# A constant row added in the PSUM bank by VectorE instead of by a matmul, in three batches of four

**Trace summary.** How to read it: one execution, slowest core, us unless ns; L and a number is a source line. 1 busy time by engine, 2 the same in 40 slices (tenths; PEclk the granted TensorE clock), 3 DMA queues, 4 the chain that set the end, 5 groups by cost and what they waited for, 6 DMA issues and landing times.

```text
span 1037.2 us, 13451 instructions
## 1 busy us (share of the span) xinstructions
PE 999.1 (96%) x4556; PEld 799.6 (77%) x4556; DVE 788.6 (76%) x1467; ACT 591.1 (57%) x972; POOL 465.6 (45%) x439
## 2 busy tenths in 40 slices
PE   6999999999999999999999999999999999999987
PEld 2566777888888888888888888888888787777775
DVE  5577568695877778796876869687677869689887
ACT  2323558656646566574656566565656666845732
POOL 0000332461808254271816346071735445575686
PEclk9999999999999999999999999999999999999999
DMA  8637445614334251442424051353414024343111
GB/s 312 255 132 256 172 182 195 251 32 150 125 122 163 87 201 59 167 190 112 162 111 174 31 227 58 144 232 122 164 50 183 26 108 141 125 180 123 62 51 72
DMA packets 47348, 147.99 MB, mean 143 GB/s; under 512 B 4632, under 2 KB 4632, under 8 KB 37552
## 3 DMA queue, kind: packets, MB, share of 16 engines
q1 hardware_dynamic: 47280, 147.14, 38.3%
HBM read 90.46 MB, written 56.66 MB: 142 GB/s over the span
## 4 chain that ended last, share of the span: by engine, by line
PE 75%; DVE 11%; issue 5%; ACT 4%; DMA 4%; POOL 2%; SPq 0%; ACTq 0%; DVEq 0%; POOLq 0%
PE kvq_ps L373 40%; PE o_ps L373 24%; PE ta_ps L386 3%; DMA xa<-x 3%; PE o_ps L485 2%; PE tx_ps L464 2%; PE ta_ps L373 2%; DVE st6a L1338 1%; DVE amax L1474 1%; DVE h L1467 1%; DVE y L1493 1%; PE o_ps L454 1%; DVE hu_lo L1425 1%; ACT xr L744 1%; ACT xr L741 1%
## 5 line engine op out<-in xcount | busy, mean ns | idle before, releaser
L373 PE MATMUL kvq_ps<-hu_hi,w_hi 128*128 128x512 f32 x512 | 204.8, 400 | 6.7 <-DVE ek L1377 4.8
L373 PE MATMUL kvq_ps<-hu_lo,w_hi 128*128 128x512 f32 x512 | 201.0, 393 | 0.0
L373 PE MATMUL kvq_ps<-hu_hi,w_lo 128*128 128x512 f32 x512 | 200.7, 392 | 0.0
L1122 POOL TENSOR_TENSOR g<-g,rows 128x512 f32<-128x512 f32 x52 | 69.8, 1351 | 260.7 <-ACT g L781 260.7
L373 PEld LDWEIGHTS kvq_ps<-hu_hi,w_hi 128*128 128x128 f32 x512 | 96.8, 189 | 30.5 <-DVE ek L1377 6.5
L1136 POOL TENSOR_TENSOR h<-h,rows 128x512 f32<-128x512 f32 x64 | 98.2, 1537 | 38.5 <-ACT h L790 38.5
L1140 POOL TENSOR_TENSOR h<-y,s 128x512 f32<-128x512 fp8e4 x64 | 83.5, 1304 | 66.0 <-DVE y L1493 66.0
L373 PEld LDWEIGHTS kvq_ps<-hu_lo,w_hi 128*128 128x128 f32 x512 | 96.8, 189 | 20.8
L373 PEld LDWEIGHTS kvq_ps<-hu_hi,w_lo 128*128 128x128 f32 x512 | 96.9, 189 | 19.1
L373 PE MATMUL o_ps<-wd_hi,xd_hi 128*128 128x512 f32 x256 | 103.2, 403 | 0.6 <-DVE xd_lo L1501 0.4
L373 PE MATMUL kvq_ps<-hq_hi,w_hi 128*128 128x512 f32 x256 | 101.7, 397 | 1.9 <-DVE xr L1400 1.9
(11 more groups left out here) (172 smaller groups left out, 2294.6 us busy)
## 6 DMA issues: line engine op xcount, KB each, us to landing
xa<-x SPq DMA_DIRECT2D x16, 1024.0 KB, 6.7
h_spill<-hu_hi SPq DMA_DIRECT2D x16, 1024.0 KB, 7.6
h_spill<-hu_lo SPq DMA_DIRECT2D x16, 1024.0 KB, 9.8
hq_hi<-h_spill SPq DMA_DIRECT2D x16, 1024.0 KB, 4.9
hq_lo<-h_spill SPq DMA_DIRECT2D x16, 1024.0 KB, 7.0
misc<-x SPq DMA_DIRECT2D x64, 256.0 KB, 2.6
out<-g SPq DMA_DIRECT2D x52, 256.0 KB, 2.0
rows<-mod_rows SPq DMA_DIRECT2D x16, 256.0 KB, 3.6
```

Of the source, the lines that this page charges most:

```text
L373: last = pe.matmul(psum, a, b, start=start and m == 0, stop=stop and m == len(parts) - 1)
L1122: nc.gpsimd.tensor_tensor(gt(b)[:, t, :], gt(b)[:, t, :], rows[:, GA, :], ALU.mult).then_inc(gg_ok, 1)
```

**Timings so far.**

| what | value |
|---|---|
| time, median of 3 runs | 1037.98 us (1037.11 to 1039.18) |
| profiled execution | 1039.01 us, span in the profile 1037.2 us |
| TensorE (PE) | busy 999.1 us (96%), 4556 matmuls |
| VectorE (DVE) | busy 788.6 us (76%) |
| ScalarE (ACT) | busy 591.1 us (57%) |
| GpSimd (POOL) | busy 465.6 us (45%) |
| chain that ended last | PE 75%, DVE 11%, issue 5%, ACT 4%, DMA 4%, POOL 2% |

**Reference program.**

```python
h = _layernorm(x) * (1 + ca) + sa
Q = fmap(h @ Wq + bq); K = fmap(h @ Wk + bk); value = h @ Wv + bv     # fmap(t) = elu(t) + 1
KV = sum(K * value, axis=1); Ksum = sum(K, axis=1)
V = Q * KV * 1.0 / (Q * Ksum + 1e-06)
x = x + ga * gelu(V @ Wo + bo)
h = _layernorm(x) * (1 + cb) + sb
x = x + gb * (quantize(h) @ quantize(weight).T + bias)
```

**Modification.** For batches 0 to 2 the 13th matmul is gone. VectorE adds the constant row, held in all 128 partitions, to the bank in place, and GELU waits for that. The row is summed into `bo_b` itself, which is loaded anew for the next batch once the last addition of the batch has read it. The split of the row into a high and a low part is left for batch 3 alone. In VectorE's order the additions stand around `h_low`, and `x2_add(b, 0)` moves behind `h_low(j, 2)`.

```diff
+            def load_bo(m):
+
+                sp.wait_ge(oc_ok, TT * CB * m)
+                sp.dma_start(bo_b[:, :], bo.to_broadcast([P, D])).then_inc(bo_ld, 16)
...
                 for kb in range(KB):
-                    product(bank[:, :], split3(d_hi[:, kb, k], d_lo[:, kb, k], wp_hi[:, kb, :], wp_lo[:, kb, :]),
-                            start=kb == 0, stop=False)
-                if t == 0:
-                    pe.wait_ge(clo_ok, b // CB + 1)
-                pe.matmul(bank[:, :], sel[:, :], crow[:, :], start=False, stop=True).then_inc(o_done, 1)
+                    last = product(bank[:, :], split3(d_hi[:, kb, k], d_lo[:, kb, k], wp_hi[:, kb, :], wp_lo[:, kb, :]),
+                                   start=kb == 0, stop=kb == KB - 1 and not by_matmul(b))
+                if by_matmul(b):
+                    if t == 0:
+                        pe.wait_ge(clo_ok, 1)
+                    last = pe.matmul(bank[:, :], sel[:, :], crow[:, :], start=False, stop=True)
+                last.then_inc(o_done, 1)
...
             def gelu(b, t):
-                act.wait_ge(o_done, TT * b + t + 1)
+                if by_matmul(b):
+                    act.wait_ge(o_done, TT * b + t + 1)
+                else:
+                    act.wait_ge(oc_ok, TT * b + t + 1)
...
             def const_sum(m):
                 dve.wait_ge(c_mm, m + 1)
-                dve.wait_ge(bo_ld, 16)
-                if m == 0:
-                    dve.wait_ge(rows_fin, 1)
-                nc.vector.tensor_tensor(ctmp(m), tx_ps[:, :], bo_b[:, :], ALU.add).then_inc(c_ok, 1)
+                dve.wait_ge(bo_ld, 16 * (m + 1))
+                to = ek if m == NB - 1 else bo_b
+                nc.vector.tensor_tensor(to[:, :], tx_ps[:, :], bo_b[:, :], ALU.add).then_inc(c_ok, 1)
...
+            def add_row(b, t):
+                dve.wait_ge(o_done, TT * b + t + 1)
+                dve.wait_ge(c_ok, b // CB + 1)
+                bank = (ta_ps if late(b) else o_ps)[t % 2]
+                nc.vector.tensor_tensor(bank[:, :], bank[:, :], bo_b[:, :], ALU.add).then_inc(oc_ok, 1)
...
                 if ended is not None:
                     batch_sums(ended)
+                add_row(b, 0)
+                add_row(b, 1)
+                h_low(j, 2)
                 x2_add(b, 0)
-                h_low(j, 2)
                 h_low(j, 3)
+                add_row(b, 2)
                 x2_add(b, 1)
+                add_row(b, 3)
                 q_adaln(b, 0)
...
             v_of(15, 3)
+            add_row(11, 0)
             batch_sums(3)
+            add_row(11, 1)
             x2_add(11, 0)
+            add_row(11, 2)
             x2_add(11, 1)
+            add_row(11, 3)
             q_adaln(11, 0)
```

More of the change, by code:

```diff
@@ L156, in adaln_block @@
             sem, ("q_mm", "qe_ok", "q_ok", "x_ok", "ln_ok", "dhi_ok", "tn_ok", "dlo_ok"))
-        wphi_ok, wplo_ok, c_mm, c_ok, chi_ok, clo_ok = map(
-            sem, ("wphi_ok", "wplo_ok", "c_mm", "c_ok", "chi_ok", "clo_ok"))
+        wphi_ok, wplo_ok, c_mm, c_ok, chi_ok, clo_ok, oc_ok = map(
+            sem, ("wphi_ok", "wplo_ok", "c_mm", "c_ok", "chi_ok", "clo_ok", "oc_ok"))
         qn = [sem(f"qn{i}") for i in range(2)]
@@ L184, in g_free, with by_matmul @@
             return b if b < NCH - BLAG else 0 if b == NCH - BLAG else b - 1
-        def ctmp(m):
-            return ek[:, :] if m == NB - 1 else h2[:, 0, :]
+        def by_matmul(b):
+            return b // CB == NB - 1
         def late(b):
@@ L331, in _ @@
                 if closing:
+                    load_bo(n)
                     load_row(n, CB1)
@@ L351, in _ @@
                 if b == NCH - BLAG:
+                    load_bo(NB - 1)
                     load_row(NB - 1, CB1)
@@ L768, in weight_high, with const_high @@
                 nc.scalar.activation(wp_hi[:, kb, :], wof[:, kb, :], ACT.Identity, scale=na[:, kb:kb + 1]).then_inc(wphi_ok, 1)
-            def const_high(m):
-                act.wait_ge(c_ok, m + 1)
-                nc.scalar.activation(crow[:, :], ctmp(m), ACT.Identity).then_inc(chi_ok, 1)
+            def const_high():
+                act.wait_ge(c_ok, NB)
+                nc.scalar.activation(crow[:, :], ek[:, :], ACT.Identity).then_inc(chi_ok, 1)
             def gelu(b, t):
@@ L904, in _ @@
             nc.scalar.preload_act_table_set(GELU_SET)
-            const_high(0)
             for j in range(BLAG, NCH - 1):
@@ L944, in _ @@
                 nc.scalar.preload_act_table_set(GELU_SET)
-                if ended is not None:
-                    const_high(ended)
             h_high(15, 0)
@@ L1005, in _ @@
             delta_high(12, 3)
-            const_high(3)
+            const_high()
             nc.scalar.preload_act_table_set(GELU_SET)
@@ L1436, in const_sum, with const_low @@
                 dve.wait_ge(c_mm, m + 1)
-                dve.wait_ge(bo_ld, 16)
-                if m == 0:
-                    dve.wait_ge(rows_fin, 1)
-                nc.vector.tensor_tensor(ctmp(m), tx_ps[:, :], bo_b[:, :], ALU.add).then_inc(c_ok, 1)
[L1442 to L1445, removed]
+                dve.wait_ge(bo_ld, 16 * (m + 1))
+                to = ek if m == NB - 1 else bo_b
+                nc.vector.tensor_tensor(to[:, :], tx_ps[:, :], bo_b[:, :], ALU.add).then_inc(c_ok, 1)
+            def const_low():
+                dve.wait_ge(chi_ok, 1)
+                nc.vector.tensor_tensor(crow[64:P, :], ek[64:P], crow[64:P, :].bitcast(f32), ALU.subtract).then_inc(clo_ok, 1)
+            def add_row(b, t):
[3 more added lines that the diff above has]
+                nc.vector.tensor_tensor(bank[:, :], bank[:, :], bo_b[:, :], ALU.add).then_inc(oc_ok, 1)
             def x2_add(b, t):
@@ L1737, in _ @@
             k_of(4, 3)
-            const_low(0)
             v_of(4, 3)
@@ L1813, in _ @@
                     const_sum(ended)
-                    const_low(ended)
                 v_of(j, 3)
@@ L1817, in _ @@
             h_low(15, 1)
+            add_row(10, 0)
+            add_row(10, 1)
+            h_low(15, 2)
             x2_add(10, 0)
-            h_low(15, 2)
             h_low(15, 3)
+            add_row(10, 2)
             x2_add(10, 1)
+            add_row(10, 3)
             q_adaln(10, 0)
@@ L1907, in _ @@
             newton_b(12, 2)
-            const_low(3)
+            const_low()
             newton_b(12, 3)
```

**Estimate beforehand.** The prediction took TensorE as the bound from 190 to about 800 us and summed 1037.98 - 10.0 (matmuls) + 2 (waits for the K sum) + 0.5 (tail) = 1030.5 us, range 1027 to 1035.

**Effect.** Change in run time: +0.73%.

The changed kernel takes 1045.80 us (median of 4, 1044.66 to 1047.33) against 1038.21 us before on the same chip: ratio 1.0073, 95% interval 1.0061 to 1.0085. The range had ended at 1035.

What follows compares the result with a forecast made beforehand.

Steps and rivals of the forecast that it cites:

- The stretch that TensorE bounds, and the worth of a matmul: 190 to about 800 us: 44 constant-row matmuls of chunks 0 to 10 go, at 0.227 us each, saving 10.0 us.
- The price of an addition: Each of 48 VectorE additions of the row costs about 684 ns, 2.7 us a chunk.
- Fits into VectorE's idle time: VectorE in the steady stretch: the additions' 2.7 us a chunk fit into 15 us of idle time.
- The delay of the K sum: Before each chunk's second K product: K sum about 1.5 us later, leaving TensorE waiting some 0.2 us a chunk, about 2 us.
- The slack: From K sum's end near 505.6 to the matmul needing its bank at 507.76: 2.1 us, less 0.9 for the shorter stream.
- The strongest way to the other side: K sum 2.5 us later, TensorE waits 1.3 us in 11 chunks, tail loses 2 us: 1044 us; chance of slower 0.06.
- The tail: End of the kernel, where VectorE and ScalarE pace TensorE: may lose half a microsecond to the additions of chunk 11.

**Why the prediction was wrong.**

The prediction was faster, 1030.5 us; the kernel became slower, 1045.8 us. The main cause: VectorE's sum of K, which frees the bank for TensorE's second K product of each chunk, came 2.2 us later in a chunk whose matmul stream had become 0.9 us shorter. TensorE waited for it 13.6 us in all, against 1.8 before. It came so late because the first residual addition was moved behind the third low part of h while the additions stood around it: with all 48 additions kept and that one instruction put back, the kernel took 1033.0 us, 12.8 us less, and 0.5% less than before the change. Between the transposes of chunk 5 and those of chunk 15 the waits took more than the 9.1 us that 40 matmuls less gave back (599.8 us against 597.4 before); the tail behind that lost another 6.1 us.

Point by point:

- **The stretch that TensorE bounds, and the worth of a matmul: right.** The prediction took 0.227 us, the spacing of starts, and not the 391 ns of the row. With neither matmul nor addition, in the old order, the kernel took 1028.6 us, 9.7 us under before; 44 x 0.227 is 10.0. The Trainium skill's page "TensorE: Matmul & The Clock Gate", section "Wait — 56ns, not 53.3ns?", gives 215.7 ns from start to start for back-to-back matmuls of 512 columns at the full clock; the traces here show 227, and the sum goes by that.
- **The price of an addition: right.** 0.70 us, where 0.68 was read from the nearest row.
- **"Fits into VectorE's idle time": for the most part, and only in the old order.** The additions still cost 4.4 us there (1033.0 against 1028.6 us), although VectorE is idle 12 of 60 us.
- **The delay of the K sum: the step that failed.** The prediction had it 1.5 us later, against a slack of 2.1 us less 0.9, and left a wait of 0.2 us a chunk (by these figures it would be 0.3). It came 2.2 us later, and the weight load was 1.24 us late, so a chunk took 59.31 us instead of 59.06, though 0.91 us of matmuls were gone. 1.4 of the 2.2 us are the later start of the first normalisation (VectorE's `q_adaln`; 13.50 instead of 12.10 us into the chunk), behind the fourth attention product, as the prediction had said; the 0.8 us from there to the K sum (7.58 instead of 6.79 us) it did not name. VectorE's instructions get longer where they meet GpSimd's, and they met others: the first normalisation took 1.77 us instead of the 0.75 it had in that chunk before, the scale 1.22 instead of 0.43, the rounding 1.45 instead of 0.69, and only part of it came back at the second normalisation (0.74 instead of 1.77, and no wait ahead of it). GpSimd's scaling by the row ran from 499.12 to 500.42, and the first normalisation could end only at 500.96. With the residual addition back in its old place it began at the same point of the chunk, took 0.84 us, and the K sum began 0.95 us earlier. The scale and the rounding were as long there as in the changed kernel (1.21 and 1.46 us), so what moving the residual addition cost within the chunk is the first normalisation's 0.93 us. The prediction names no instruction that gets longer.
- **The slack: 1.85 us and not 2.1.** It was read at the second K product's matmul (507.76), but what waits for the bank is its weight load, which came at 507.54. Where it waits, it starts 0.80 us behind the K sum's start (507.57 behind 506.77; 500.91 behind 500.11 with the residual addition put back); before the change the K sum started at 504.89, so that point was 505.69. Less 0.91 us for the shorter stream, 0.94 us are left: a K sum 2.19 us later gives a wait of 1.25 us (1.24 measured), and one 1.24 us later, as with the residual addition put back, 0.30 (0.30 measured).
- **The strongest way to the other side had the wait and nearly the time, for a reason that was only part of it.** It was written as VectorE, held for the fourth attention product, coming 2.5 us late to the K sum, TensorE waiting 1.3 us a chunk and 2 us lost in the tail, 1044 us. The wait came (1.24 us a chunk) and the tail lost more, so 1044 is near 1045.8 in part by luck. VectorE is held for that product with the residual addition put back too (first normalisation 13.50 us into the chunk in both), and that kernel is 0.5% faster than before. Its weight was the error as well: the chance of a slower kernel was put at 0.06.
- **The tail: half a microsecond forecast, 6.1 measured** (260.05 against 254.00 us from chunk 15's transposes on). Up to the projection of chunk 11 it loses 2.2 us: TensorE waits 3.6 us for the K sum of chunk 15 (1.1 before), and behind that wait matmuls start every 0.43 us instead of 0.23. At the projection of chunk 12 TensorE waits 3.1 us instead of 1.9, the granted clock reads 0.50 for the next 5 us, the lower of its two levels (1.2 GHz), and some 2.7 us go up to the projection of chunk 13. The rest of the 6.1 us is not taken apart. The four matmuls of chunk 11 were to be worth nothing; with them back in place of chunk 11's additions the time was 1043.2 us, some 2.6 less, and in its profile that projection began 0.5 us earlier and ran at the full clock.
- **The order is not slow by itself.** With the matmul kept and no additions, the moved residual addition left the time where it was (1038.2 us). With neither matmul nor addition it cost 2.9 us (1031.5 against 1028.6).

The K sum is also not the only thing that VectorE can bring late. With the sum moved ahead of two of VectorE's other instructions, TensorE's waits for it in the steady stretch went, and the time rose to 1052.7 us: 18.1 us of waits for the quantized rows came in their place.

What stays open: which of TensorE's waits bring the clock down. Behind the wait of 3.1 us before chunk 12's projection it read 0.50 in the changed kernel and 1.00 in the kernel with the residual addition put back.

**What to carry to other kernels.**

When work moves from the bounding engine to one with idle time, the shorter stream of the first takes its part of the other's slack too: here 0.9 of 1.85 us, before a single addition was counted. Read the slack at the weight load, which waits for the bank, and not at its matmul. Add up the path to the first instruction that the bounding engine waits for, and price each VectorE instruction at the length it has beside the GpSimd instruction that it will newly meet. And look at the weight loads' waits, not only at the matmuls': a stall of 0.3 us a chunk showed there alone.

**What the runs showed of the hardware.**

VectorE's instructions with two inputs in SBUF stood still beside a GpSimd instruction that had begun ahead of them: three of them ended 0.54 to 0.55 us behind the GpSimd instruction that they met (500.96 behind 500.42, 511.36 behind 510.81, 514.52 behind 513.97). The K sum, which reads one of its inputs from PSUM, took 0.74 us in each of these chunks, also from 506.77 on, beside a GpSimd instruction that ran from 506.25 to 507.97. The Trainium skill's page "SBUF — State Buffer", section "Who interferes with whom", says that a VectorE instruction with two SBUF inputs contends with a GpSimd instruction that reads SBUF, that the port pair that they share is an exclusive lock, and that the order of issue decides who blocks. The trace agrees: the first normalisation's 1.77 us are 1.23 us up to the end of GpSimd's instruction and 0.54 us behind it. Before the change the same normalisation began 0.08 us ahead of GpSimd's scaling instead of 0.07 us behind it (498.10 and 498.18): there it took 0.75 us, and GpSimd's instruction 1.82 instead of 1.30.

A longer wait can mean a lower clock, and need not: in the changed kernel, with four matmuls less and four additions more in chunk 11, TensorE waited 3.1 us instead of 1.9, and the 13 matmuls behind the wait took 5.7 us (875.28 to 880.99) instead of 3.1 (871.60 to 874.72 before). With the residual addition put back, behind a wait of the same length, the granted clock stayed at 1.00 and 13 matmuls took 3.1 us (863.56 to 866.68):

```profile
871.60 0.50 PE L373 MATMUL ta_ps<-wp_hi,hu_hi 128*128 128x512 f32 x1 [1.88 <-DVE hu_lo L1425]
...
863.56 0.50 PE L380 MATMUL ta_ps<-wp_hi,hu_hi 128*128 128x512 f32 x1 [3.08 <-DVE hu_lo L1434]
```

The first row is of the kernel before, the second of the one with the residual addition put back.
